# A block with adaptive normalization, a phasor sum and sixteen experts: group 0's rows one unit later, routing tables turned round, and the choice of experts made in parts

## The chip, the cores and the metric

The kernel runs on one core of a Trainium2 chip. The core has TensorE (matrix products), VectorE, ScalarE and GpSimd (elementwise work) and SyncE (here only a queue of transfers). In the profile they are PE, DVE, ACT, POOL and SP; PEld is the loading of weights into TensorE. SBUF is the on-chip memory of 128 partitions, PSUM the memory that TensorE adds its results up in. The metric is the device time of one execution in microseconds.

## The reference

The input x has 4 sequences of 1024 rows with 256 numbers. What is computed, cut to what matters:

```python
mod = silu(c) @ wmod                       # sa, ca, ga, sb, cb, gb for each sequence
h = layernorm(x) * (1 + ca) + sa
k, v = h @ Wk, h @ Wv                      # 16 heads of 64: 1024 channels
pos   = real(cumsum(v * rotor) * conj(rotor)) / sqrt(t)
assoc = real(cumsum(v * conj(key shifted by one row)) * key) / sqrt(t)   # key = exp(10i * k)
x = x + ga * ((pos * g0 + assoc * g1) @ Wo)
h = layernorm(x) * (1 + cb) + sb
probs = softmax(h @ router)                # 16 experts; the two best of each row
# each expert takes its rows in order, up to 320 for each of the two choices
out[row] += weight * (silu(h @ gate_w[e]) * (h @ up_w[e])) @ down_w[e]
x = x + gb * out
```

## The kernel before

The 4096 rows are eight **groups** of 512 (g = 0 to 7, two windows for each of four sequences), and the 1024 channels are eight blocks of 128. A **unit** u (0 to 63) is one group and one channel block, u = 8g + cb. Each engine has its instructions in a fixed order written out by hand, with semaphores between them; nothing is reordered.

In unit u VectorE makes the turns (phases) of unit u + 1 (`turns`, L1116), the products with the position rotors (L1133) and the keys' rotors (L1141, L1142), two pairs of running sums (L1156, L1165) and a product (L1177). TensorE makes the keys for the next unit (`turns_of_keys`, L599), the values (`values`, L608), transposes, and `project_out(u - 4)` (L526), which multiplies the heads of four units ago with Wo and sums over the eight blocks of a group in PSUM. The last of the eight first adds eight matmuls with the matrix `fix` (L523). ScalarE rounds the turns (L851), makes sines and cosines and copies, and GpSimd makes the position probe, adds halves (L1505) and starts a transfer that adds two kinds of heads.

When group g - 1 is projected, `read_heads(g - 1)` on VectorE gates the result and adds x (L1105, then L1109); it stands in the unit with cb = 3 of group g. ScalarE then takes sums (cb = 3), squares (cb = 4) and applies the second normalization (cb = 5, L794 through `ln_apply`); GpSimd makes the reciprocal root between (`rstd`, L1472). TensorE transposes the result at cb = 7. In units 6 to 11 TensorE, besides, builds the matrix `fix` (`transpose_wv`, `even_fix`, L548).

The last group has a shorter way at the end: VectorE adds the last heads (L1276, L1279), reads the projection, normalizes (L1290, L1295), TensorE transposes and makes the router's logits, and ScalarE copies them (L1000).

Then comes the **routing** on VectorE. `logits` holds, for each partition, 32 row tiles (n) of 16 experts (e); 32 tiles of 128 rows are the 4096 rows. For k = 0 and 1 it takes the largest logit over e (L1313), compares (L1315), multiplies with descending expert numbers (L1316), reduces over e (L1317) to find the first match, and writes a one or zero into `choices`, a 2-byte table in the order k, e, n (L1318). Between the two it masks the first choice (L1320). All other tables are in the order n, e. A running sum over `choices` (L1322) and matrix products give ranks (L1331, L1334) and slots (L1342, L1345). Eight **chunks** of four tiles turn slots into a list of rows: GpSimd makes distances (L1560), VectorE writes eight 0/1 tables of 128 x 128 (L1365) and two more (L1369, L1370), ScalarE two, TensorE multiplies (L681).

Last come 79 blocks of 128 gathered rows through the experts, in a pipeline over all engines, and the sum of the two outputs of each row.

## Time and profile before

| | |
|---|---|
| median of three runs | 873.82 us (872.15 to 875.9) |
| the profiled execution | 877.31 us |
| its span | 875.6 us |
| busy in the span: TensorE, VectorE, ScalarE, GpSimd | 703.7, 614.6, 463.7, 596.7 us |
| attention part | from about 20 to 505 us |
| routing and row list | about 505 to 575 us |
| expert blocks, then the sums | about 575 to 833 us, then to the end |

The span runs from the first to the last instruction; the 1.7 us over it lie around the execution. The busy time of the whole span says little here, because the three stages have different limits: it is to be read by stretch. In a timeline row the number in brackets at the end is how long the engine sat idle before it, with what ended the wait.

### The profile page before, as it was taken

The numbers are of one execution on the slowest core, as the hardware profiler recorded it, in microseconds if no ns is written. First come the engines' busy times: TensorE is split into PE (matmuls) and PEld (weight loads), VectorE is DVE, ScalarE is ACT, GpSimd is POOL, SyncE is SP. The second block draws the span as 40 slices with busy tenths as digits, with TensorE's granted clock in tenths as the row PEclk, the third lists the DMA queues.
The fourth block names the chain that finished last, engine by engine and source line by source line (L and its number), as shares of the span: only waits on it lengthen the run. The fifth ranks groups of instructions, "written<-read, shape, count | busy, mean of one in ns | idle before, by whom it ended". The sixth has DMA issues, their size and how long they took to land.

```text
span 875.6 us, 11894 instructions
## 1 busy us (share of the span) xinstructions
PE 703.7 (80%) x2529; PEld 424.1 (48%) x2531; DVE 614.6 (70%) x1080; ACT 463.7 (53%) x1277; POOL 596.7 (68%) x668
## 2 busy tenths in 40 slices
PE   3998898989989799898998730469999999999700
PEld 2344464555545456454564630335666656556400
DVE  2599969998999989999999779932222222222368
ACT  3796656778767778668855211613333333333342
POOL 6677749878878789787887511347777777777700
PEclk9999999999989999999999955569999999999955
DMA  4534335748448475564654579022222222222297
GB/s 144 193 73 96 73 72 114 178 100 238 94 100 230 103 197 117 120 172 94 160 105 97 144 234 348 19 85 85 84 84 84 84 86 88 78 84 85 67 328 253
DMA packets 67615, 113.56 MB, mean 130 GB/s; under 512 B 8880, under 2 KB 46768, under 8 KB 67568
## 3 DMA queue, kind: packets, MB, share of 16 engines
q0 software_dynamic: 16656, 53.75, 27.4%
q1 hardware_dynamic: 48800, 59.27, 19.9%
q8 instruction: 16, 0.26, 0.1%
q10 hardware_dynamic: 2112, 0.01, 0.1%
q14 instruction: 31, 0.25, 0.1%
HBM read 48.66 MB, written 31.33 MB: 91 GB/s over the span
## 4 chain that ended last, share of the span: by engine, by line
PE 41%; DVE 21%; POOL 14%; issue 10%; DMA 9%; ACT 3%; DVEq 1%; SPq 0%; POOLq 0%; ACTq 0%
PE ps L711 16%; PE ps L727 8%; POOL position_heads L1491 6%; DMA position_heads<-egu 6%; PE ps L599 4%; PE ps L608 3%; DVE egu L1156 3%; PE ps L526 3%; POOL egu L1483 3%; POOL head_parts L1505 2%; PE ps L703 2%; PE ps L719 2%; DVE egu L1142 2%; DVE ps L1165 2%; DVE trig L1365 2%
## 5 line engine op out<-in xcount | busy, mean ns | idle before, releaser
L1491 POOL TENSOR_TENSOR position_heads<-egu,rotor_tables 128x1024 f32<-128x1024 f32 x64 | 139.6, 2181 | 59.7 <-DVE egu L1156 56.7
L599 PE MATMUL ps<-egu,attention_weights 128*128 128x512 f32 x256 | 139.1, 670 | 43.5 <-DVE turns L1116 41.8
L711 PE MATMUL ps<-egu,xgT 128*128 x316 | 152.2, 604 | 2.9 <-issue 1.2
L1412 DVE TENSOR_TENSOR head_parts<-head_parts,ps 128x256 f32<-128x256 f32 x79 | 33.3, 421 | 146.5 <-ACT head_parts L1011 146.5
L526 PE MATMUL ps<-attention_weights,head_parts 128*128 128x256 f32 x512 | 125.0, 389 | 4.9 <-POOL head_parts L1505 4.9
L608 PE MATMUL ps<-egu,attention_weights 128*128 128x512 f32 x256 | 126.7, 619 | 0.0
L1011 ACT ACTIVATE head_parts<-ps 128x256 f32<-128x256 f32 x79 | 30.3, 384 | 142.7 <-PE ps L711 142.7
L1505 POOL TENSOR_TENSOR head_parts<-position_heads 128x512 f32<-128x512 f32 x63 | 95.9, 1523 | 14.3 <-DMA position_heads<-egu 14.2
L526 PEld LDWEIGHTS ps<-attention_weights,head_parts 128*128 128x128 f32 x512 | 95.4, 194 | 17.9 <-POOL head_parts L1505 5.3
L1599 POOL DMA_INDIRECT y_scratch<-xr_and_h,row_indices x79 | 79.7, 1009 | 25.4 <-issue 20.6
L599 PEld LDWEIGHTS ps<-egu,attention_weights 128*128 128x128 f32 x256 | 49.6, 205 | 95.4 <-DVE turns L1116 54.4
L1595 POOL DMA_INDIRECT xa<-h_scratch,row_indices x79 | 78.9, 999 | 20.6 <-issue 14.4
L1483 POOL TENSOR_TENSOR egu<-egu,rotor_tables 128x512 f32<-128x512 f32 x64 | 76.8, 1200 | 17.0 <-ACT egu L809 13.1
L608 PEld LDWEIGHTS ps<-egu,attention_weights 128*128 128x128 f32 x256 | 52.7, 206 | 69.7 <-issue 67.6
L727 PE MATMUL ps<-rotor_tables,h2T 128*128 x316 | 81.4, 380 | 0.6 <-ACT h2T L1015 0.6
L1177 DVE TENSOR_TENSOR egu<-ps,trig 128x1024 f32<-128x1024 f32 x64 | 78.3, 1223 | 1.1
L711 PEld LDWEIGHTS ps<-egu,xgT 128*128 128x128 f32 x316 | 54.3, 192 | 45.5 <-issue 45.3
L865 ACT ACTIVATE abs_turns<-turns 128x512 f32<-128x512 f32 x64 | 39.8, 622 | 38.8 <-DVE turns L1116 38.0
L809 ACT ACTIVATE egu<-ps,gate_cols 128x256 f32<-128x256 f32 x64 | 30.3, 474 | 56.2 <-PE ps L608 55.9
L1408 DVE COPY xgT<-ps 128x256 f32<-128x256 f32 x79 | 33.5, 425 | 37.2 <-PE ps L703 37.2
L1499 POOL DMA_DIRECT2D position_heads<-egu x63 | 55.6, 882 | 4.5 <-DVE egu L1177 3.5
L727 PEld LDWEIGHTS ps<-rotor_tables,h2T 128*128 128x128 f32 x316 | 53.9, 190 | 5.2 <-issue 1.1
(209 smaller groups left out, 1339.0 us busy)
## 6 DMA issues: line engine op xcount, KB each, us to landing
position_heads<-egu POOLq DMA_DIRECT2D x63, 512.0 KB, 4.9
y_scratch<-xgT SPq DMA_DIRECT2D x8, 1024.0 KB, 8.1
egu<-y_scratch SPq DMA_DIRECT2D x16, 512.0 KB, 8.3
xa<-in_L_attn_x_dram SPq DMA_DIRECT2D x8, 512.0 KB, 4.0
xr_and_h<-in_L_attn_x_dram SPq DMA_DIRECT2D x8, 512.0 KB, 4.9
x_scratch<-xr_and_h SPq DMA_DIRECT2D x8, 512.0 KB, 3.4
egu<-in_L_ffn_gate_w_dram SPq DMA_DIRECT2D x16, 256.0 KB, 6.2
egu<-in_L_ffn_up_w_dram SPq DMA_DIRECT2D x16, 256.0 KB, 6.4
```

The source lines that it names most:

```text
L526: last = nc.tensor.matmul(ps[:, WO + q // 2, (q % 2) * D:(q % 2 + 1) * D], mixed[:, u % 4, q * P:(q + 1) * P], wo[:, cb, :], start=(cb == ...
L599: last = nc.tensor.matmul(ps[:, U, :], wk[:, k, cb * P:(cb + 1) * P], hT[:, g % 2, k, :], start=(k == 0), stop=(k == KT - 1))
L608: last = nc.tensor.matmul(ps[:, V + u % 2, :], wv[:, k, cb * P:(cb + 1) * P], hT[:, g % 2, k, :], start=(k == 0), stop=(k == KT - 1))
L711: last = nc.tensor.matmul(ps[:, 2 + (s - 1) % 2, :], xgT[:, k, (s - 1) % 4, :], egu_v[:, ds(e, 1), k, :], start=(k == 0), stop=(k == KT - 1))
L727: last = nc.tensor.matmul(ps[:, 6 + (s - 3) % 2, 0:D], hidT[:, k, (s - 3) % 4, :], edn_v[:, ds(e, 1), k, :], start=(k == 0), stop=(k == KT ...
L1177: v.tensor_tensor(heads_a[:, s, :, :].rearrange("p r (par i) -> p r par i", par=2), pair(EA).unsqueeze(2).to_broadcast([P, 2, 2, HW]), tri ...
L1483: gp.tensor_tensor(odd_p[:, s, :, :], v_odd[:, s, :].unsqueeze(1).to_broadcast([P, 2, HW]), tab[:, cb, :, HW:WIN], ALU.mult).then_inc(odd_ ...
L1491: gp.tensor_tensor(heads_p[:, s, :, :].rearrange("p r (par i) -> p r par i", par=2), sums_p[:, s, :, :].unsqueeze(2).to_broadcast([P, 2, 2 ...
L1499: gp.dma_start(heads_p[:, u % 2, :, :], heads_a[:, u % 2, :, :], accum_op=ALU.add).then_inc(kinds_in[u % 2], 16)
L1505: gp.tensor_tensor(mixed[:, u % 4, :], heads_p[:, u % 2, 0, :], heads_p[:, u % 2, 1, :], ALU.add).then_inc(mixed_done, 1)
L1595: gp.indirect_dma_start(out=xg[:, s4, :], out_offset=None, in_=h2_d, in_offset=bass.IndirectOffsetOnAxis(ap=idxc[:, s4, 0:1], axis=0)).the ...
L1599: gp.indirect_dma_start(out=y_d, out_offset=bass.IndirectOffsetOnAxis(ap=idxc[:, s4, 1:2], axis=0), in_=ysb[:, s8, :], in_offset=None).the ...
```

## The change

1. **Group 0's rows one unit later.** For g = 1 `read_heads(0)`, the sums, the squares, `rstd` and the second `ln_apply` stand at cb = 4, 4, 5, 5, 6 in place of 3, 3, 4, 4, 5. The other groups stay.
2. **The fix matmuls of the last group** are a function of their own, put after the loop, ahead of the last four `project_out`.
3. **Tables in the order e, n.** `logits`, `eqt`, `lmask` and `expo` have the row tiles innermost, as `choices` had before. Reductions over experts read through a turned view.
4. **The choice in parts.** A function `choose(k, n0, n1)` does the choice for some tiles. The first choice of tiles 0 to 23 (six groups) stands between the last sum of the attention and the last `read_heads`; the second choice of these and both of tiles 24 to 27 stand after the last group's normalization; the last four tiles come after the last logits.
5. **GpSimd** writes three small tables before the last `rstd`, not after it.
6. **Eight L1365 become two** `tensor_tensor` of 4 x 128 elements, and TensorE waits once for four of its products.

```diff
-        logits = sb("logits", [P, NT, E])
+        logits_e = sb("logits", [P, E, NT])
+        logits = logits_e[:, :, :].rearrange("p e n -> p n e")
...
-        eqt = vf[:, 0:2 * NE].rearrange("p (k n e) -> p k n e", k=2, n=NT)
-        lmask = vf[:, 2 * NE:3 * NE].rearrange("p (n e) -> p n e", n=NT)
+        eqt = vf[:, 0:2 * NE].rearrange("p (k e n) -> p k e n", k=2, n=NT)
+        lmask = vf[:, 2 * NE:3 * NE].rearrange("p (e n) -> p e n", n=NT)
...
+            def project_fix(g):
+
+                for q in range(Q // 2):
+                    for k in range(KT):
+                        nc.tensor.matmul(ps[:, WO, q * D:(q + 1) * D], hT[:, g % 2, k, HW + q * P:HW + (q + 1) * P],
+                                         fix[:, k, :], start=False, stop=False, skip_group_check=True)
...
-                    for q in range(Q // 2):
-                        for k in range(KT):
-                            nc.tensor.matmul(ps[:, WO, q * D:(q + 1) * D], hT[:, g % 2, k, HW + q * P:HW + (q + 1) * P],
-                                             fix[:, k, :], start=False, stop=False, skip_group_check=True)
+                    if g < NG - 1:
+                        project_fix(g)
...
+            project_fix(NG - 1)
             project_out(NU - 4)
...
-                if cb == 3 and g:
+                if cb == (4 if g == 1 else 3) and g:
                     read_heads(g - 1)
...
+            def choose(k, n0, n1):
+
+                src = (logits_e, lmask)[k][:, :, n0:n1]
+                eq, one_hot = eqt[:, k, :, n0:n1], ohe[:, k, :, n0:n1]
+                step_(v.tensor_reduce(m1[:, k, n0:n1], of_tile(src), AX.X, ALU.max))
+                step_(v.tensor_tensor(eq, src, over_e(m1[:, k, n0:n1]), ALU.is_equal))
+                step_(v.tensor_tensor(eq, eq, e16.unsqueeze(2).to_broadcast([P, E, n1 - n0]), ALU.mult))
+                step_(v.tensor_reduce(first[:, n0:n1], of_tile(eq), AX.X, ALU.max))
+                step_(v.tensor_tensor(one_hot, eq, over_e(first[:, n0:n1]), ALU.is_equal))
+                if k == 0:
+                    step_(v.scalar_tensor_tensor(lmask[:, :, n0:n1], one_hot, NEG, src, ALU.mult, ALU.add))
...
+            dve.wait_ge(rt_iota, 2)
+            dve.wait_ge(lg_copied, NG - 2)
+            choose(0, 0, NT - 2 * Q)
 
             read_heads(NG - 1)
...
+            choose(1, 0, NT - 2 * Q)
+            dve.wait_ge(lg_copied, NG - 1)
+            choose(0, NT - 2 * Q, NT - Q)
+            choose(1, NT - 2 * Q, NT - Q)
             dve.wait_ge(rt_iota, 5)
             dve.wait_ge(lg_copied, NG)
             dve.wait_ge(wo_done, NU)
...
+            choose(0, NT - Q, NT)
+            choose(1, NT - Q, NT)
...
-            step_(v.tensor_tensor(eqt, oh, ps[:, A:A + 2, :].rearrange("p k (e n) -> p k n e", n=NT), ALU.mult))
+            step_(v.tensor_tensor(eqt, ohe, ps[:, A:A + 2, :].rearrange("p k (e n) -> p k e n", n=NT), ALU.mult))
...
-            step_(v.tensor_reduce(rsel[:, :, :], eqt, AX.X, ALU.add))
+            step_(v.tensor_reduce(rsel[:, :, :], eqt.rearrange("p k e n -> p k n e"), AX.X, ALU.add))
...
-                for s in range(8):
-                    k, n = s // 4, s % 4
-                    if s == 0 and not isinstance(i, int):
-
-                        dve.wait_ge(map_mm, i - 1)
-                    v.tensor_scalar(pos_hot[:, c, s, :], iota_b, posf[:, k, ds(i * 4 + n, 1)], None,
-                                    ALU.is_equal).then_inc(pos_done, 1)
+                if not isinstance(i, int):
+
+                    dve.wait_ge(map_mm, i - 1)
+                for k in range(2):
+                    v.tensor_tensor(pos_hot[:, c, 4 * k:4 * k + 4, :], iota_b.unsqueeze(1).to_broadcast([P, 4, P]),
+                                    posf[:, k, ds(i * 4, 4)].unsqueeze(2).to_broadcast([P, 4, P]), ALU.is_equal).then_inc(pos_done, 1)
...
-            rstd(var2_done, 1, rs2, sh2, ve2, nm2, NG, rstd2_done)
 
 
             pool.wait_ge(trig_done, NU)
...
             gp.iota(e16, [[-1, E]], base=E, channel_multiplier=0, allow_small_or_imprecise_dtypes=True).then_inc(rt_iota, 1)
+            rstd(var2_done, 1, rs2, sh2, ve2, nm2, NG, rstd2_done)
```

The names in the rows below are the program's buffers: `turns` is the phase table, `ps` is PSUM, `xr_and_h` holds the rows of x, `egu` and `attention_weights` are large buffers in which smaller tables lie.

VectorE around units 11 and 12, before: the two row instructions are the fourth and fifth rows here.

```order
L1165 SCALAR_TENSOR_TENSOR ps<-ps,assoc_carry,egu 128x256 x2
L1177 TENSOR_TENSOR egu<-ps,trig 128x1024
L1116 SCALAR_TENSOR_TENSOR turns<-rounded_turns,ps 128x512
L1105 SCALAR_TENSOR_TENSOR ps<-ps,inv_sqrt_t,mod_rows 128x256 x4
L1109 TENSOR_TENSOR xr_and_h<-ps,xr_and_h 128x256 x4
L1133 SCALAR_TENSOR_TENSOR ps<-ps,gate_cols,rotor_tables 128x512
```

The same place on VectorE after the change (its line numbers are seven higher here):

```order
L1184 TENSOR_TENSOR egu<-ps,trig 128x1024
L1123 SCALAR_TENSOR_TENSOR turns<-rounded_turns,ps 128x512
L1140 SCALAR_TENSOR_TENSOR ps<-ps,gate_cols,rotor_tables 128x512
L1148 SCALAR_TENSOR_TENSOR ps<-ps,gate_cols,trig 128x512
L1149 SCALAR_TENSOR_TENSOR egu<-ps,gate_cols,trig 128x512
L1163 SCALAR_TENSOR_TENSOR egu<-ps,position_carry,egu 128x256 x2
L1172 SCALAR_TENSOR_TENSOR ps<-ps,assoc_carry,egu 128x256 x2
L1184 TENSOR_TENSOR egu<-ps,trig 128x1024
L1123 SCALAR_TENSOR_TENSOR turns<-rounded_turns,ps 128x512
L1112 SCALAR_TENSOR_TENSOR ps<-ps,inv_sqrt_t,mod_rows 128x256 x4
L1116 TENSOR_TENSOR xr_and_h<-ps,xr_and_h 128x256 x4
```

The whole of unit 11 and the turns of unit 13 have moved ahead of the two row instructions.

TensorE at the end of attention, before (L526 is the projection, L534 and L566 are transposes, L523 the fix matmuls):

```order
L534 MATMUL ps<-ident,egu 128x128 x4
L526 MATMUL ps<-attention_weights,head_parts 128x256 x12
L534 MATMUL ps<-ident,egu 128x128 x4
L526 MATMUL ps<-attention_weights,head_parts 128x256 x4
L523 MATMUL ps<-even_fix,egu 128x256 x4
L526 MATMUL ps<-attention_weights,head_parts 128x256 x4
L566 MATMUL ps<-ident,h2T 128x128 x8
```

The same place on TensorE after it:

```order
L539 MATMUL ps<-ident,egu 128x128 x4
L531 MATMUL ps<-attention_weights,head_parts 128x256 x4
L512 MATMUL ps<-even_fix,egu 128x256 x4
L531 MATMUL ps<-attention_weights,head_parts 128x256 x8
L539 MATMUL ps<-ident,egu 128x128 x4
L531 MATMUL ps<-attention_weights,head_parts 128x256 x8
L571 MATMUL ps<-ident,h2T 128x128 x8
```

The fix matmuls have moved ahead of four projections and one set of transposes (each row of this list stands for twice as many passes in the trace).

VectorE at the end of attention, before (L1279 is the last sum of heads, L1295 the end of the normalization, L1313 the first instruction of the routing):

```order
L1279 TENSOR_TENSOR head_parts<-egu 128x512
L1105 SCALAR_TENSOR_TENSOR ps<-ps,inv_sqrt_t,mod_rows 128x256 x4
...
L1295 SCALAR_TENSOR_TENSOR position_heads<-position_heads,rstd,mod_rows 128x256 x4
L1313 TENSOR_REDUCE top_logit<-logits 128x32
L1315 TENSOR_TENSOR attention_weights<-logits,top_logit 128x512
L1316 TENSOR_TENSOR attention_weights<-attention_weights,abs_turns 128x512
```

VectorE there after the change:

```order
L1310 TENSOR_TENSOR head_parts<-egu 128x512
L1296 TENSOR_REDUCE top_logit<-logits 128x24
L1297 TENSOR_TENSOR attention_weights<-logits,top_logit 128x16x24
L1298 TENSOR_TENSOR attention_weights<-attention_weights,abs_turns 128x16x24
L1299 TENSOR_REDUCE first_index<-attention_weights 128x24
L1300 TENSOR_TENSOR choices<-attention_weights,first_index 128x16x24
L1302 SCALAR_TENSOR_TENSOR attention_weights<-choices,logits 128x16x24
L1112 SCALAR_TENSOR_TENSOR ps<-ps,inv_sqrt_t,mod_rows 128x256 x4
...
L1329 SCALAR_TENSOR_TENSOR position_heads<-position_heads,rstd,mod_rows 128x256 x4
L1296 TENSOR_REDUCE top_logit<-attention_weights 128x24
```

Six instructions now stand ahead of the row instructions, and after the normalization come 5 + 11 more for the first 28 tiles and 11 for the last four.

## Rows read from the trace of the kernel before

**Rows 1.** Busy time by stretch: span, PE, PEld, DVE, ACT, POOL, PEclk, DMA.

```profile
420.00:480.00 60.00, 54.34 (x185) 32.41 (x185) 58.21 (x91) 39.58 (x112) 49.07 (x38) 0.97 0.53 121
540.00:575.00 35.00, 9.84 (x64) 6.91 (x64) 33.55 (x103) 16.54 (x25) 14.40 (x22) 0.50 0.30 93
575.00:830.00 255.00, 246.37 (x948) 148.48 (x948) 70.42 (x162) 82.58 (x237) 188.09 (x317) 0.99 0.27 83
```

**Rows 2.** Timeline, units 11 and 12: start, length, engine, line, idle before.

```profile
116.52 0.68 DVE L1116 SCALAR_TENSOR_TENSOR turns<-rounded_turns,ps 128x512 f32<-128x512 f32 x1
117.13 2.06 ACT L794 ACTIVATE xa<-xa,shift,rstd 128x256 f32<-128x256 f32 x4
124.78 1.88 PE L599 MATMUL ps<-egu,attention_weights 128*128 128x512 f32 x4
124.98 1.67 DVE L1105 SCALAR_TENSOR_TENSOR ps<-ps,inv_sqrt_t,mod_rows 128x256 f32<-128x256 f32 x4 [7.79 <-PE ps L526]
126.70 0.60 ACT L851 ACTIVATE rounded_turns<-ps 128x512 f32<-128x512 f32 x1 [5.59 <-PE ps L599]
127.88 0.75 DVE L1133 SCALAR_TENSOR_TENSOR ps<-ps,gate_cols,rotor_tables 128x512 f32<-128x512 f32 x1
133.71 0.68 DVE L1116 SCALAR_TENSOR_TENSOR turns<-rounded_turns,ps 128x512 f32<-128x512 f32 x1
134.30 0.75 DVE L1133 SCALAR_TENSOR_TENSOR ps<-ps,gate_cols,rotor_tables 128x512 f32<-128x512 f32 x1
```

**Rows 3.** Timeline, end of attention.

```profile
494.22 3.50 PE L526 MATMUL ps<-attention_weights,head_parts 128*128 128x256 f32 x8 [4.87 <-POOL head_parts L1505]
...
498.82 0.69 DVE L1279 TENSOR_TENSOR head_parts<-egu 128x512 f32<-128x512 f32 x1
...
499.73 1.89 PE L523 MATMUL ps<-even_fix,egu 128*128 128x256 f32 x8
...
501.45 1.89 PE L526 MATMUL ps<-attention_weights,head_parts 128*128 128x256 f32 x8
...
503.38 1.67 DVE L1105 SCALAR_TENSOR_TENSOR ps<-ps,inv_sqrt_t,mod_rows 128x256 f32<-128x256 f32 x4 [3.87 <-PE ps L526]
```

**Rows 4.** Timeline, routing: normalization's end, last logits, first and last steps.

```profile
510.23 1.67 DVE L1295 SCALAR_TENSOR_TENSOR position_heads<-position_heads,rstd,mod_rows 128x256 f32<-128x256 f32 x4
...
517.65 0.22 ACT L1000 ACTIVATE logits<-ps 128x64 f32<-128x64 f32 x1 [3.69 <-PE ps L661]
...
517.96 0.69 DVE L1313 TENSOR_REDUCE top_logit<-logits 128x32 f32<-128x512 f32 x1 [6.05 <-issue]
...
529.62 2.29 DVE L1322 TENSOR_TENSOR_SCAN rounded_turns<-choices,xa 128x1024 bf16<-128x1024 bf16 x1
...
542.01 0.22 DVE L1347 TENSOR_TENSOR far_if_dropped<-far_if_dropped,ranks 128x64 f32<-128x64 f32 x1
```

**Rows 5.** Groups by line and shape, DVE: busy us, mean ns of one, idle.

```profile
L1318 DVE TENSOR_TENSOR choices<-attention_weights,first_index 128x512 bf16<-128x512 f32 x2 | 4.8, 2380 | 0.1
L1369 DVE SCALAR_TENSOR_TENSOR xr_and_h<-head_parts,row_ids_of_tiles 128x316 bf16<-128x316 f32 x8 | 3.8, 480 | 0.0
L1342 DVE TENSOR_TENSOR attention_weights<-choices,slot_offsets 128x1024 f32<-128x1024 bf16 x1 | 1.9, 1864 | 0.0
L1317 DVE TENSOR_REDUCE first_index<-attention_weights 128x32 f32<-128x512 f32 x2 | 1.4, 686 | 0.1
L1334 DVE TENSOR_REDUCE ranks<-attention_weights 128x64 f32<-128x1024 f32 x1 | 1.2, 1211 | 0.0
L1320 DVE SCALAR_TENSOR_TENSOR attention_weights<-choices,logits 128x512 f32<-128x512 bf16 x1 | 1.0, 1014 | 0.0
```

**Rows 6.** Timeline, VectorE in the last two chunks.

```profile
562.80 2.37 DVE L1365 TENSOR_SCALAR trig<-abs_turns,pos_f 128x128 bf16<-128x128 bf16 x8
565.89 1.38 DVE L1365 TENSOR_SCALAR trig<-abs_turns,pos_f 128x128 bf16<-128x128 bf16 x8
```

**Rows 7.** One line's instructions: min/median/max ns, first and last start us.

```profile
L1365 DVE TENSOR_SCALAR trig<-abs_turns,pos_f x64: 241/244/1237, 544.4 to 567.0; 128x128 bf16<-128x128 bf16 x64
```

More of the change, by code:

```diff
@@ L679, in map_chunk @@
                 for s in range(8):
-                    wait(pe, pos_done, i * 8 + s + 1)
+                    if s % 4 == 0:
+                        wait(pe, pos_done, i * 2 + s // 4 + 1)
                     last = nc.tensor.matmul(ps[:, MISC, 0:2 * NBLK], pos_hot[:, c, s, :], hot[:, c, s // 4, s % 4, :, :],
@@ L984, in _ @@
                     ln_apply(xa, xa, rs1, sh1, rstd1_done, 2 * (g + 2), xn_done)
-                if cb == 3 and g:
+                if cb == (4 if g == 1 else 3) and g:
                     sums_of_x2(g - 1)
-                if cb == 4 and g:
+                if cb == (5 if g == 1 else 4) and g:
                     squares_of_x2(g - 1)
-                if cb == 5 and g:
+                if cb == (6 if g == 1 else 5) and g:
                     ln_apply(xn2, xr, rs2, sh2, rstd2_done, 2 * g, h2n_done)
@@ L1258, in _ @@
                     table_angle(m)
-                if cb == 3 and g:
+                if cb == (4 if g == 1 else 3) and g:
                     read_heads(g - 1)
@@ L1271, in _, with step_, over_e, of_tile @@
                     dve.wait_ge(modr_done, 4)
+            chain[0] = 0
+            def step_(ins):
+                link(ins, rt)
+            def over_e(ap):
+                return ap.unsqueeze(1).to_broadcast([P, E, ap.shape[-1]])
+            def of_tile(ap):
+                return ap.rearrange("p e n -> p n e")
+            def choose(k, n0, n1):
[8 more added lines that the diff above has]
+                    step_(v.scalar_tensor_tensor(lmask[:, :, n0:n1], one_hot, NEG, src, ALU.mult, ALU.add))
             u = NU - 1
@@ L1309, in _ @@
             dve.wait_ge(wo_done, NU)
[L1310 to L1321 removed]
+            choose(0, NT - Q, NT)
+            choose(1, NT - Q, NT)
             v.tensor_tensor_scan(cum.rearrange("p k e n -> p (k e n)"), oh_flat[:, 1:1 + 2 * NE], segm, 0.0,
                                  ALU.add, ALU.mult).then_inc(rt_count, 1)
[L1324 removed]
+            step_(v.tensor_tensor(expo, logits_e[:, :, :], over_e(m1[:, 0, :]), ALU.subtract))
             v.tensor_tensor(m1[:, 1, :], m1[:, 1, :], m1[:, 0, :], ALU.subtract).then_inc(rt_exp_in, 1)
@@ L1397, in _ @@
             step_(v.tensor_scalar(keep[:, :, :], rsel[:, :, :], float(CAP), None, ALU.is_lt))
-            step_(v.tensor_reduce(zsum[:, :], expo, AX.X, ALU.add))
+            step_(v.tensor_reduce(zsum[:, :], of_tile(expo), AX.X, ALU.add))
             step_(v.reciprocal(wgt[:, 0, :], zsum[:, :]))
@@ L1529, in _ @@
                     rstd(var1a_done, g + 1, rs1, sh1, ve1, nm1, g + 2, rstd1_done)
-                if cb == 4 and g:
+                if cb == (5 if g == 1 else 4) and g:
                     rstd(var2a_done, g, rs2, sh2, ve2, nm2, g, rstd2_done)
-            rstd(var2_done, 1, rs2, sh2, ve2, nm2, NG, rstd2_done)
             pool.wait_ge(trig_done, NU)
```

24 lines of the change are left out of this document (3 added, 21 removed).

## The prediction

> **What bounds the kernel now.** I read the busy time by stretch first, then the chain of waits, then the timeline where the chain changes engine. In the attention part VectorE is the engine with no room: 58.2 of 60 us busy in the stretch shown, against 54.3 for TensorE and 49.1 for GpSimd [rows 1]. Between attention and the expert blocks VectorE is alone on the path (33.6 of 35 us, TensorE at half clock with nothing that matters). From 575 us TensorE is busy 246 of 255 us. The change touches nothing there, so that part is a constant tail, and whatever is won earlier reaches the end whole. The weight loads that run beside the routing are issued at the end of attention, not by the routing, and the blocks begin late enough for them. So the question is only how many microseconds VectorE's path loses, at four places. Times below are of the profiled execution (877.31 us, span 875.6 us), which is 3.5 us above the median of 873.82; I take the differences over to the median.
>
> **1. The rows of group 0, one unit later.** In unit 11 VectorE stands 7.79 us before it may read the projection of group 0, because TensorE first built the fix matrix in the same unit. Meanwhile unit 11's own products lie behind that wait on VectorE's queue, though their inputs are there (the last L599 group has long ended, TensorE's row at 124.78 is already unit 12) [rows 2]. After the change unit 11's work comes first. It takes from the products to the next turns 133.71 - 127.88 = 5.83 us. Starting at about 117.25 it ends at 123.1. The next thing, the turns of unit 13, needs TensorE's keys, which still stand behind the projection: they start at 124.78, ScalarE has rounded them at 126.70 + 0.60 = 127.3. So a new wait of 4.2 us takes the place of 7.8. Then turns 0.6 and the rows 127.88 - 124.98 = 2.9: the products of unit 12 start at 130.8, where they stood at 134.30. That is 3.5 us. TensorE's next projection, which starts the sum in the same bank anew, waits for the rows until 130.8 and delays the keys behind it to about 132.6; rounded at 135.2 they are due at 130.8 + 5.8 = 136.6. What is late next: the second normalization of group 0 is one unit later too, and its L794 pass on ScalarE (2.06 us by the like row at 117.13) now stands just before TensorE's transposes of unit 15. TensorE waits there some 2.7 us; I follow it through keys, rounding and copy, with a unit of 6.4 us, and find the products of unit 16 about 0.4 us late. SyncE waits for the same pass before it loads the next x rows, zeroes and fetches weights; the first of these is read in unit 19, four units or 25 us later, and costs nothing. Term: -3.1, bounds 0 (the gap filled by TensorE and ScalarE) and -3.6.
>
> **2. The end of attention.** Two edits meet. The eight fix matmuls leave the path: they start at 499.73 and the projection behind them at 501.45, so 1.72 us; in their new place TensorE stood idle 4.87 us (the row at 494.22), which hides them. VectorE's L1105, now at 503.38, could start at 503.38 - 1.72 = 501.66 [rows 3]. But VectorE now puts the first choice for 24 row tiles, six instructions on 384 elements, between its last sum and L1105. Their price: a 512-element operation takes 0.686, a 1024-element one 1.211, so 1.03 ns an element and 0.16 us fixed [rows 5]; 384 elements in order cost 0.56, and 0.03 between two. Two of the six are reductions over experts, which in the new layout step 32 words from element to element. No row has a 4-byte read of this kind. The nearest are 2-byte reads that step: 512 elements in 1.014, 1024 in 1.864 [rows 5], both 1.67 ns an element, 1.6 times the plain rate. I take that: 0.80 each. Sum 4 x 0.59 + 2 x 0.83 = 4.0; from 499.53 to 503.55. So L1105 starts 0.2 us later than before: the cover of 3.87 us is used up and the gain of the fix matmuls goes to waste. Bounds of the place: -0.3 (reductions at plain rate) and +2.2 (4.34 ns an element, the rate of the stepping 2-byte write in L1318, 2.38 us). The move of the reciprocal root on GpSimd behind three small writes costs nothing, since GpSimd waits for VectorE then.
>
> The skill speaks against this layout. The Trainium skill, "Vector Engine (DVE) Microarchitecture Reference", section 5.2, has a port at full rate only where at least two adjacent 4-byte words follow one another, and gives 1.73 ns per column for one source that hops and about 2.5 for a step of 24 words on both sources. The rows at 1.67 ns agree with the first; by 2.5 the saving below would be some 4 us smaller, about 865.6, an estimate from that page.
>
> **3. Choosing the experts.** Before, VectorE waits for the last logits until 517.96 and then works to 529.62: 11.66 us in eleven instructions, two of them 2.38 us each [rows 4, 5]. After, L1295 ends at 511.9 + 0.2. Second choice for 24 tiles: 3 x 0.59 + 2 x 0.83 = 3.4. Both choices for four more tiles: 11 instructions of 64 elements, which cost 0.22 and 0.25 to 0.26 with the step to the next (row at 542.01): 2.9. VectorE is ready at 518.4, the logits of the last group at 518.2: nothing to wait for. Then 11 more small ones, 2.9: the scan starts at 521.25 in place of 529.62. Term, with the 0.2 of place 2 inside: -8.4. ScalarE's copy of the logits now writes with steps; its 0.22 us can grow by about 0.1, and only the last of them counts.
>
> **4. Behind the choice.** The two products with the choices (L1331 and L1342) read them in order: 1.86 becomes 1.22, -1.3 together. The two reductions over experts behind them (L1334 and L1345) now step: 1.21 becomes 1.87 at the rate taken, +1.3. Sum 0; bounds -1.3 and +5.5. The reduction L1398 lies beside the first gathers and is free.
>
> **5. The position maps, eight chunks.** A chunk lasts 565.89 - 562.80 = 3.09 us and VectorE is never idle in it. Its eight L1365 take 2.37 us, but 1.38 in the last chunk, where GpSimd no longer runs beside them: one of the eight is held for 1.24 us, about the length of GpSimd's own operation [rows 6, 7]. Two operations of 512 elements cost 2 x 0.61 = 1.22 back to back where eight cost 1.30. GpSimd's operation still shuts VectorE out for the same microsecond. So -0.08 a chunk, -0.5; bounds -0.6 and +1.0 (GpSimd's little spare operation, too, is then kept waiting by the longer ones).
>
> **Sum:** -3.1 - 8.4 + 0 - 0.5 = -12.0 us. The profiled run would be 865.3, the median 861.8.
>
> **The rivals.**
> (a) The stepping reductions run at the plain rate. Then place 2 gives -0.3, the scan starts at 520.5 (-9.1), place 4 -1.3: -14.0, 859.8. For it: every row of a reduction is at plain rate; against it: each stepping access in the trace costs.
> (b) A 4-byte step costs more than 1.67 ns; take halfway to the write's 4.34, 3.0. Then a reduction of 384 takes 1.31: L1105 starts 1.2 us late, the second choice is ready at 520.8 and the scan at 524.0 (-5.6); the two of 1024 take 3.23, so place 4 is +2.7. Sum -3.1 - 5.6 + 2.7 - 0.5 = -6.5: 867.3. For it: 4-byte steps are as wide as 128 bytes here, against 64 in the rows; against it: the two kinds of read in the rows agree to the hundredth. At 4.34 itself -3.1 - 2.7 + 5.5 - 0.5 = -0.8: 873.0, no change. The microarchitecture page of the Trainium skill would lead to (b) if its small-step figure held.
> (c) The gap in unit 11 is only moved: TensorE, behind by its wait for the rows of group 0 before it may start the next projection and then for the normalization, hands it back to VectorE within group 1. Then term 1 is 0 and the sum -8.9: 864.9. For it: VectorE still waits 4.2 us. Against it: TensorE has 5.7 us in 60 to spare [rows 1], and the wait that goes was all before one instruction.
> (d) Slower than before: what made L1318 slow is not the stepping write but a two-source operation that turns 4-byte numbers into 2-byte ones. Then the sixteen L1365 successors cost 2.38 instead of 0.61. Against 1.30 that is +3.4 a chunk, +27 in all, and the choices win only 5: +19, 893. It decides from about 1.3 us each. Against it: L1369 writes 2-byte results from 4-byte ones, 316 elements in 0.48, the plain rate [rows 5].
>
> **How the numbers follow.** The forecast 0.48, (a) 0.18, (b) 0.15 and its extreme 0.03, (c) 0.12, (d) 0.03, something unseen 0.01. Likeliest time 861.8. Forecast, (a), (c) and (b) up to its halfway price run from 859.8 to 867.3; the scatter of the medians (the three runs lie 3.7 us apart) adds about 1.5 below, and above only what (b) leaves out: 858.3 to 867.5. Within 0.5% (4.4 us, about what a measurement of this kernel can tell from no change) lie only the extreme of (b) and a mixture of (b) and (c): 0.04. Slower 0.03, faster 0.93.
>
> **What the profile would show.** One wait of about 4 us before the turns of unit 13 and none of 7.8 before L1105's successor; the products of unit 12 3.5 us earlier and the next groups shifted by 3. No wait before the last group's rows, and they start within 0.5 us of 503.4 less the shift. The reductions at 0.80 for 384 elements and 1.87 for 1024: plain 0.56 and 1.22 means (a), 1.1 and above means (b). No wait for the last logits, and about 3 us from them to the scan. A chunk of about 3.0 us. I am wrong if the small operations cost more than 0.26 with their waits (22 of them lie on the path), if a chunk grows, or if the shift of group 0 is gone by group 2.

## The result and the profile after

| | before | after |
|---|---|---|
| median, seven runs each | 875.9 us (872.15 to 881.04) | 866.96 us (861.35 to 868.72) |
| the profiled execution, its span | 877.31, 875.6 us | 865.69, 864.0 us |
| ratio of the times | | 0.9893 (95%: 0.9869 to 0.9917), which is 9.4 us (7.3 to 11.5); the medians differ by 8.9 |

The time lies in the range; it is 5.2 us above the forecast of 861.8. Of these, 2.1 us are the median of before, higher in this comparison than the 873.82 that the forecast started from; 3.1 us are missing gain. The two profiled executions differ by 11.6 us, but 2.5 of that is not the change: the products of unit 10, ahead of everything that was moved, start at 110.69 us before and at 108.16 after. So positions below are counted from unit 10, and the change is worth 9.1 us in this pair.

**The first place.** VectorE's timeline in units 11 to 16 after the change, its rows with a wait (start, length, engine, line, idle before), as an answer to [rows 2]:

```profile
124.81 0.69 DVE L1123 SCALAR_TENSOR_TENSOR turns<-rounded_turns,ps 128x512 f32<-128x512 f32 x1 [4.05 <-ACT rounded_turns L858]
...
128.31 0.75 DVE L1140 SCALAR_TENSOR_TENSOR ps<-ps,gate_cols,rotor_tables 128x512 f32<-128x512 f32 x1
...
134.51 0.69 DVE L1123 SCALAR_TENSOR_TENSOR turns<-rounded_turns,ps 128x512 f32<-128x512 f32 x1 [0.30 <-ACT rounded_turns L858]
136.20 0.76 DVE L1140 SCALAR_TENSOR_TENSOR ps<-ps,gate_cols,rotor_tables 128x512 f32<-128x512 f32 x1 [1.00 <-ACT egu L816]
...
155.57 0.69 DVE L1123 SCALAR_TENSOR_TENSOR turns<-rounded_turns,ps 128x512 f32<-128x512 f32 x1 [0.61 <-ACT rounded_turns L858]
157.27 0.76 DVE L1140 SCALAR_TENSOR_TENSOR ps<-ps,gate_cols,rotor_tables 128x512 f32<-128x512 f32 x1 [1.00 <-ACT egu L816]
```

The wait of 7.79 has become one of 4.05, as forecast, and the products of unit 12 (128.31) are 3.46 us earlier. Then two pairs of new waits give it back: 0.30 + 1.00 before unit 13, 0.61 + 1.00 before unit 16. TensorE's timeline there and the busy time by stretch (span, PE, PEld, DVE, ACT, POOL, PEclk, DMA) say why:

```profile
128.44 3.41 PE L531 MATMUL ps<-attention_weights,head_parts 128*128 128x256 f32 x8 [2.15 <-DVE xr_and_h L1116]
...
149.15 0.93 PE L539 MATMUL ps<-ident,egu 128*128 128x128 f32 x4 [2.62 <-ACT egu L801]
149.87 3.32 PE L531 MATMUL ps<-attention_weights,head_parts 128*128 128x256 f32 x8
```

```profile
128.00:132.00 4.00, 3.56 (x9) 2.90 (x10) 4.00 (x8) 0.68 (x2) 2.00 (x3) 0.61 0.79 159
...
149.10:153.00 3.90, 3.85 (x12) 3.30 (x13) 3.90 (x8) 2.47 (x5) 3.22 (x4) 0.56 0.55 160
```

After each of two waits, 2.15 and 2.62 us, the granted clock averages 0.61 and 0.56, most of the stretch at the 1.2 GHz level, and a projection (L531) that takes 1.89 us at the 2.4 GHz level takes 3.41 and 3.32. The keys behind it come late. Counted from unit 10 and against before, the products start earlier by 3.46 us in unit 12, 1.99 in units 13 to 15, 0.19 in unit 16, 0.09 in units 20 to 28.

The sign stood in the trace of before, in a row that I had not used. TensorE's timeline before, unit 12:

```profile
134.44 2.78 PE L599 MATMUL ps<-egu,attention_weights 128*128 128x512 f32 x4 [3.90 <-DVE turns L1116]
```

Four keys' matmuls take 2.78 us after a wait of 3.90, and 1.88 in the row at 124.78 [rows 2]. VectorE was not held up by it there.

**The end of attention**, as an answer to [rows 3]. First TensorE, then VectorE:

```profile
483.89 1.89 PE L512 MATMUL ps<-even_fix,egu 128*128 128x256 f32 x8
485.62 1.89 PE L531 MATMUL ps<-attention_weights,head_parts 128*128 128x256 f32 x8
490.47 3.62 PE L531 MATMUL ps<-attention_weights,head_parts 128*128 128x256 f32 x8 [2.96 <-POOL head_parts L1524]
...
495.07 0.69 DVE L1310 TENSOR_TENSOR head_parts<-egu 128x512 f32<-128x512 f32 x1
...
495.68 0.82 DVE L1296 TENSOR_REDUCE top_logit<-logits 128x24 f32<-128x384 f32 x1
496.53 0.56 DVE L1297 TENSOR_TENSOR attention_weights<-logits,top_logit 128x384 f32<-128x384 f32 x1
...
499.75 1.67 DVE L1112 SCALAR_TENSOR_TENSOR ps<-ps,inv_sqrt_t,mod_rows 128x256 f32<-128x256 f32 x4
```

From L1310 to L1112 nothing waits: 4.68 us, against 4.56 in before. The fix matmuls (L512) end ahead of a wait of 2.96 us of TensorE, which hides them. Counted from the products of unit 63, L1112 starts 0.18 us later than before; 0.2 was forecast. That count moves by itself: in the other kernels with this part as changed L1112 starts from 0.19 us earlier to 0.02 later, and in those with it as before from 0.07 earlier to 0.19 later. Steadier is the distance from the last sum of heads: 4.68 or 4.69 us in six kernels as changed, 4.56 to 4.74 in four as before. The stepping reduction costs 0.82 us, the operation in order 0.56.

**The routing**, as an answer to [rows 4]:

```profile
508.25 0.80 DVE L1296 TENSOR_REDUCE top_logit<-attention_weights 128x24 f32<-128x384 f32 x1
...
514.02 0.28 ACT L1007 ACTIVATE logits<-ps 128x64 f32<-128x64 f32 x1 [3.68 <-PE ps L667]
...
514.69 0.26 DVE L1296 TENSOR_REDUCE top_logit<-logits 128x4 f32<-128x64 f32 x1
...
517.67 2.29 DVE L1342 TENSOR_TENSOR_SCAN rounded_turns<-choices,xa 128x1024 bf16<-128x1024 bf16 x1
```

The wait of 6.05 us for the last logits is gone: they are there at 514.30, VectorE comes to them at 514.69. The scan starts 8.14 us earlier against unit 63 (8.4 forecast; 8.3 to 8.5 in five of the kernels below).

Groups by line and shape, VectorE (busy us, mean ns of one, idle), as an answer to [rows 5]:

```profile
L1299 DVE TENSOR_REDUCE first_index<-attention_weights 128x24 f32<-128x384 f32 x2 | 1.6, 808 | 0.1
L1354 DVE TENSOR_REDUCE ranks<-attention_weights 128x64 f32<-128x1024 f32 x1 | 1.9, 1856 | 0.0
L1351 DVE TENSOR_TENSOR attention_weights<-choices,ps 128x1024 f32<-128x1024 bf16 x1 | 1.2, 1214 | 0.0
L1388 DVE SCALAR_TENSOR_TENSOR xr_and_h<-head_parts,row_ids_of_tiles 128x316 bf16<-128x316 f32 x8 | 10.1, 1264 | 0.0
L1384 DVE TENSOR_TENSOR trig<-abs_turns,pos_f 128x512 bf16<-128x512 bf16 x16 | 11.2, 740 | 0.0
```

The products got cheaper (1.86 to 1.21) by as much as the reductions got dearer (1.21 to 1.86). L1388, which is L1369 of before, went from 480 ns to 1264. The timeline of one chunk after, as an answer to [rows 6]:

```profile
538.44 1.28 DVE L1384 TENSOR_TENSOR trig<-abs_turns,pos_f 128x512 bf16<-128x512 bf16 x2
...
538.67 0.50 POOL L1578 TENSOR_TENSOR spare<-one 128x1 f32<-128x1 f32 x1 [0.89 <-DVE xr_and_h L1389]
539.13 1.69 POOL L1579 TENSOR_TENSOR head_parts<-abs_turns,blk_f 128x632 f32<-128x632 f32 x1
539.65 1.52 DVE L1388 SCALAR_TENSOR_TENSOR xr_and_h<-head_parts,row_ids_of_tiles 128x316 bf16<-128x316 f32 x1
...
541.09 0.48 DVE L1389 SCALAR_TENSOR_TENSOR xr_and_h<-head_parts,row_ids_of_tiles 128x316 bf16<-128x316 f32 x1
541.49 0.68 DVE L1384 TENSOR_TENSOR trig<-abs_turns,pos_f 128x512 bf16<-128x512 bf16 x1
```

A chunk is 541.49 - 538.44 = 3.05 us, from 3.09. The microsecond for which VectorE is shut out has moved from one of the eight small operations to L1388 (in six of the eight chunks; in the first it meets L1384, in the last nothing).

### The profile page after: what moved, and what is told of

Same layout as the page of the kernel before. It is cut to its first block, busy times and chain, and to the rows that moved or that the text cites. A ratio compares the mean times of both kernels' runs of the same rounds, so it can differ in the third digit from the quotient of the medians.

```text
span 864.0 us, 11801 instructions
## 1 busy us (share of the span) xinstructions
PE 702.5 (81%) x2530; PEld 425.7 (49%) x2531; DVE 615.3 (71%) x1054; ACT 463.8 (54%) x1277; POOL 603.1 (70%) x668
## 4 chain that ended last, share of the span: by engine, by line
PE 45%; DVE 19%; POOL 12%; issue 10%; DMA 7%; ACT 4%; DVEq 1%; SPq 0%; POOLq 0%; ACTq 0%
PE ps L718 17%; PE ps L734 8%; PE ps L604 6%; DMA position_heads<-egu 5%; POOL position_heads L1510 5%; PE ps L613 5%; PE ps L531 4%; DVE egu L1163 2%; DVE ps L1172 2%; PE ps L710 2%; POOL egu L1502 2%; PE ps L726 2%; POOL head_parts L1524 2%; DVE egu L1149 2%; DVE ps L1148 1%
## 5 line engine op out<-in xcount | busy, mean ns | idle before, releaser
L604 PE MATMUL ps<-egu,attention_weights 128*128 128x512 f32 x256 | 134.9, 653 | 38.2 <-DVE turns L1123 36.5
L531 PE MATMUL ps<-attention_weights,head_parts 128*128 128x256 f32 x512 | 128.6, 397 | 5.1 <-POOL head_parts L1524 3.0
L613 PE MATMUL ps<-egu,attention_weights 128*128 128x512 f32 x256 | 124.0, 608 | 0.0
L531 PEld LDWEIGHTS ps<-attention_weights,head_parts 128*128 128x128 f32 x512 | 97.5, 198 | 19.2 <-POOL head_parts L1524 3.4
```

Of the source, the lines that this page charges most:

```text
L531: last = nc.tensor.matmul(ps[:, WO + q // 2, (q % 2) * D:(q % 2 + 1) * D], mixed[:, u % 4, q * P:(q + 1) * P], wo[:, cb, :], start=(cb == ...
L604: last = nc.tensor.matmul(ps[:, U, :], wk[:, k, cb * P:(cb + 1) * P], hT[:, g % 2, k, :], start=(k == 0), stop=(k == KT - 1))
L613: last = nc.tensor.matmul(ps[:, V + u % 2, :], wv[:, k, cb * P:(cb + 1) * P], hT[:, g % 2, k, :], start=(k == 0), stop=(k == KT - 1))
```

## The experiments

The question left by the traces: is the first term lost to TensorE's waits alone, or to the lowered clock behind them, and is the rest the routing? A short word for a sum below: "gain at unit n" is how much earlier than before the products of that unit start, counted from unit 10.

**Group 0 one unit later, alone.**

```diff
-                if cb == 3 and g:
+                if cb == (4 if g == 1 else 3) and g:
                     read_heads(g - 1)
```

and the same for the four other steps of part 1, in the kernel before.

> The kernel before with part 1 alone (group 0's rows and its second normalization one unit later). Theory G (the gain is given back, as the trace of the changed kernel suggests): the products of unit 12 start 3.5 us earlier against unit 10 than in the kernel before; then VectorE waits 0.3 us before the turns of unit 14 and 1.0 before the products of unit 13, and 0.6 and 1.0 again at unit 16, so that from unit 16 on 0.0 to 0.5 us are left; time against before within 1 us. Theory P (the prediction's own term): 3.1 us are kept from unit 16 on.

Measured: 874.37 us (10 runs; before 875.23), ratio 0.9993 (0.9973 to 1.0014). The gains are those of the changed kernel to the hundredth: 3.46 at unit 12, 1.99 at 13, 0.19 at 16, 0.09 at 28. Part 1 alone is worth no time that can be told from none, and it loses its gain without help from the other parts.

**Everything but part 1.** The changed kernel with `cb == 3`, 3, 4, 4, 5 for all groups.

> The changed kernel with part 1 undone. Theory G: the same time as the changed kernel (within 1 us), so all of the gain, 8 to 9 us against before, is the routing's: L1105's successor starts 0.2 us after the end of the first choice as before, the scan 8.1 to 8.4 us earlier against the last products of attention. Theory P: 3.1 us slower than the changed kernel, that is 6 us faster than before.

Measured: 867.76 us (4 runs), ratio 0.9913 (0.9881 to 0.9944), 7.6 us. Against unit 63 the scan starts 8.48 us earlier than before and the sums of rows behind the last chunk 8.87. Its median is 0.8 us above the changed kernel's, where it would stand 3.1 above it if part 1 had kept its term (the two come from different sets of runs, whose medians of before differ by 0.7). The routing and the row list are the gain.

**The tables turned round, nothing else.** The choice in one piece at its old place, eight small maps, fix matmuls at their old place.

```diff
-            choose(0, 0, NT - 2 * Q)
             read_heads(NG - 1)
...
-            choose(1, 0, NT - 2 * Q)
...
-            choose(0, NT - Q, NT)
-            choose(1, NT - Q, NT)
+            choose(0, 0, NT)
+            choose(1, 0, NT)
```

> The kernel before with the tables in the order e, n and nothing else (choice of all 32 tiles in one piece after the last logits, eight instructions per map, rows of group 0 at their old place). From the rates 1.03 and 1.67 ns an element: the choice takes 4 x 1.04 + 7 x 0.72 = 9.2 us in place of 11.66, the two products with the choices 1.22 in place of 1.86, the two reductions behind them 1.87 in place of 1.21: 2.5 us in all before the position maps. The rival, that the layout is what gives most of the gain, wants over 5 us.

Measured: 873.62 us (10 runs), ratio 0.9982 (0.9962 to 1.0002). VectorE's timeline of this kernel, first and last step of the choice:

```profile
516.71 1.01 DVE L1293 TENSOR_REDUCE top_logit<-logits 128x32 f32<-128x512 f32 x1 [6.10 <-issue]
...
525.97 2.29 DVE L1331 TENSOR_TENSOR_SCAN rounded_turns<-choices,xa 128x1024 bf16<-128x1024 bf16 x1
```

The choice takes 9.26 us in place of 11.66: a reduction costs 1.01 instead of 0.69, the write to `choices` 0.69 instead of 2.38. Behind it nothing changes (against unit 63 the scan is 2.21 us earlier and the sums of rows 2.21; 2.5 was expected). So of the 8.1 us by which the changed kernel's scan is earlier the layout gives 2.2, and the rest, some six, is left for the choice made in parts. That is a difference between kernels: no run has the parts without the layout, nor GpSimd's earlier tables (part 5) alone.

**TensorE's two waits covered.** The changed kernel, in which TensorE makes the keys of unit 14 before it waits for group 0's rows, and in unit 15 projects before it waits for group 0's normalization.

```diff
-                if u + 1 < NU:
+                if u + 1 < NU and u != CB + 5:
                     turns_of_keys(u + 1)
                 values(u)
...
+                if u == 2 * CB - 1:
+                    project_out(u - LAG)
                 transpose_bank(u)
-                if u >= LAG:
+                if u == CB + 4:
+                    turns_of_keys(u + 2)
+                if u >= LAG and u != 2 * CB - 1:
                     project_out(u - LAG)
```

> The changed kernel with TensorE's order altered at two places of group 1: the keys of unit 14 before the projection of unit 8 (which waits for group 0's rows), and the projection of unit 11 before the transposes in unit 15 (which wait for group 0's normalization). Theory G, that TensorE's two waits and the slow matmuls behind them give the 3.5 us back: VectorE's waits of 0.3 + 1.0 at units 13 and 14 and 0.6 + 1.0 at unit 16 go, and the products of unit 16 stand 3.3 us or more earlier against unit 10 than in the kernel before; 3 us faster than the changed kernel. Rival W, that VectorE waits there for something else: both waits stay.

Measured: 864.18 us (4 runs), ratio 0.9882 (0.9853 to 0.9911). TensorE's timeline of this kernel, the same two places:

```profile
128.82 2.00 PE L531 MATMUL ps<-attention_weights,head_parts 128*128 128x256 f32 x8 [0.43 <-DVE xr_and_h L1120]
...
148.05 0.63 PE L539 MATMUL ps<-ident,egu 128*128 128x128 f32 x4 [0.90 <-ACT egu L805]
```

The waits are 0.43 and 0.90, the projection takes 2.00, VectorE waits nowhere from the products of unit 12 to unit 16, and the gain stays: 3.47 at unit 12, 3.47 at 16, 3.49 at 28, 3.46 at 63. Its median is 2.8 us under the changed kernel's, but against before the two ratios are 0.9882 and 0.9893, 1.0 us apart, and their intervals overlap. So the 3 us of device time that I expected are not shown; what shows 3.4 us, at units 16 to 28, is the trace.

**The wait filled instead of covered.** This tells the two readings apart: if the wait itself delays the keys, filling it changes nothing; if the clock does, filling helps. The kernel before with part 1, and the four transposes of unit 12, which stand just ahead of the wait, made five times over. The order stays as it is.

```diff
-            def transposes(src, k, done):
-                for q in range(Q):
+            def transposes(src, k, done, times=1):
+                for q in [q for _ in range(times) for q in range(Q)]:
...
-                        transposes(xa, what[2], tp1_done)
+                        transposes(xa, what[2], tp1_done, 5 if u == CB + 4 else 1)
```

> The kernel before with part 1, and in unit 12 TensorE makes the four transposes five times over, the same values into the same place, before it signals them (1.7 us more of work), so that it does not stand idle for the 2.15 us before the projection of unit 8. Theory C (the clock): what makes the projection take 3.4 us in place of 1.9 is the lowered clock after the idle time; without the idle time it takes 1.9, VectorE's waits of 0.30 and 1.00 us at units 13 and 14 go, and the products of unit 13 stand 3.5 us earlier against unit 10 than in the kernel before (2.0 in the run with part 1 alone). Rival W (the wait itself makes TensorE late, at whatever clock): the two waits stay. The second loss, at unit 16, stays in both.

Measured: one run, 873.77 us. TensorE's timeline and the busy time by stretch of this kernel:

```profile
126.14 2.35 PE L534 MATMUL ps<-ident,xa 128*128 128x128 f32 x20
128.89 1.99 PE L526 MATMUL ps<-attention_weights,head_parts 128*128 128x256 f32 x8 [0.40 <-DVE xr_and_h L1109]
...
148.12 0.63 PE L534 MATMUL ps<-ident,egu 128*128 128x128 f32 x4 [2.62 <-ACT egu L794]
148.58 1.89 PE L526 MATMUL ps<-attention_weights,head_parts 128*128 128x256 f32 x8
```

```profile
129.00:133.00 4.00, 4.00 (x14) 2.60 (x15) 4.00 (x7) 0.67 (x2) 2.01 (x2) 1.00 0.94 206
145.50:148.10 2.60, 0.00 (x0) 0.01 (x1) 2.56 (x5) 2.44 (x5) 2.60 (x2) 1.00 0.15 27
148.10:152.00 3.90, 3.88 (x16) 2.77 (x17) 3.90 (x7) 2.47 (x5) 3.18 (x4) 1.00 0.60 165
```

With useless work in the wait the projection starts as late as ever, yet the clock stays at 1.00, it takes 1.99 us and the gain at unit 13 is 3.47 in place of 1.99. The wait is over at the same time and only the clock differs: it is the clock. The second place went against what I had written: I expected that loss to stay. The wait of 2.62 us is there, TensorE does nothing in it, and still the clock stays at 1.00 behind it; the projection takes 1.89 and only 0.1 us is lost (gain 3.36 at unit 16). The gain is 3.26 at unit 28. The whole run was little faster all the same, since in later groups 2.1 us went again (gain 1.19 at unit 63; what takes such gains is under "What was not expected of the hardware").

**Each wait covered alone.** In the changed kernel, first only the move of `turns_of_keys`, then only the move of `project_out`, as in the diff of the kernel with both.

> The changed kernel with only the keys of unit 14 put before the projection of unit 8. The 1.5 us at unit 13 come back (products of unit 13 3.5 us earlier against unit 10 than in the kernel before). Unit 15 decides between two readings of the second loss. Reading H: the wait for the normalization (2.6 us) is only harmful with the lowered clock behind it, and after a first wait that has gone the clock stays up, as in the run with the wait filled: 0.1 to 0.4 us lost at unit 16. Reading I: that wait costs 1.8 us by itself: 1.7 us left at unit 16.

> The changed kernel with only the projection of unit 11 put before the transposes of unit 15. The 1.5 us at unit 13 stay lost (0.30 and 1.00 waits as in the changed kernel, 2.0 us kept), and nothing more is lost at unit 16 (2.0 us kept from there on), whether or not the clock falls in unit 15, since the projection now fills the wait.

Measured, one run each: 864.69 us with the first wait covered, 863.75 with the second (before, one run, 876.65). TensorE's timelines, the first kernel, then the second:

```profile
150.20 0.63 PE L539 MATMUL ps<-ident,egu 128*128 128x128 f32 x4 [2.62 <-ACT egu L803]
150.66 1.89 PE L531 MATMUL ps<-attention_weights,head_parts 128*128 128x256 f32 x8
```

```profile
130.45 3.27 PE L531 MATMUL ps<-attention_weights,head_parts 128*128 128x256 f32 x8 [2.15 <-DVE xr_and_h L1118]
...
151.16 0.63 PE L539 MATMUL ps<-ident,egu 128*128 128x128 f32 x4 [0.90 <-ACT egu L803]
```

With the first covered the wait of 2.62 us is untouched and costs 0.1 us again: gains 3.46 at unit 12, 3.46 at 13, 3.36 at 16, 3.26 at 28. With the second covered the first loss comes as before (1.99 at unit 13) and nothing is lost at 16 (1.99). So the wait of 2.62 us does not cost 1.8 us by itself, which rules out reading I: it was dear in all four programs with both waits bare (the projection behind it takes 3.30 to 3.58 us), and not in the two whose first wait was filled or covered (1.89). That the first wait, 18 us earlier, decides about the second is not shown by this. These are six traces of one execution each, and at other places the clock falls in one execution and not in another though TensorE's waits before are the same (last section).

**Two steps of the choice earlier still.** The kernel with both waits covered; the first reduction and comparison of the choice for 24 tiles go ahead of VectorE's wait for the last position heads.

```diff
+            dve.wait_ge(lg_copied, NG - 2)
+            choose(0, 0, NT - 2 * Q, others=False)
             u = NU - 1
             dve.wait_ge(fpos_done, NU)
...
-            choose(0, 0, NT - 2 * Q)
+            choose(0, 0, NT - 2 * Q, first_two=False)
```

> The run with TensorE's order altered, and besides the first two of the six instructions of the first choice (0.82 + 0.56 us, they don't need GpSimd's table) ahead of VectorE's wait for the last position heads (2.1 to 2.4 us). Theory: they vanish in that wait; the last rows start 1.4 us earlier against the products of unit 63 (against the kernel before: -1.5), and everything behind moves with them: 1.4 us faster than the run with TensorE's order altered alone, about 862.8. Rival, that TensorE's last projection is then the later one: only 0.9 us or less of the 1.4 arrives.

Measured: 862.69 us (6 runs, 857.69 to 865.23), ratio 0.9863 (0.9835 to 0.9892): the lowest median of all kernels here, clearly under before, not separated from the changed kernel by the intervals. VectorE's timeline of it:

```profile
485.06 0.81 DVE L1301 TENSOR_REDUCE top_logit<-logits 128x24 f32<-128x384 f32 x1
485.90 1.72 DVE L1302 TENSOR_TENSOR attention_weights<-logits,top_logit 128x384 f32<-128x384 f32 x1
487.65 2.17 DVE L1316 TENSOR_TENSOR egu<-egu,position_heads 128x1024 f32<-128x1024 f32 x1
```

The last rows start 1.32 us earlier against unit 63 than in before, and 0.19 us earlier without this edit: 1.13 of the 1.4 us that I had counted. L1302 takes 1.72 instead of 0.56; GpSimd's operation on the position heads runs from 485.03 to 487.20. The reduction L1301, with one input in SBUF, runs beside the same operation in its usual 0.81. The Trainium skill ("SBUF — State Buffer", "SBUF: two separate sides") states that a VectorE operation with two SBUF inputs and a GpSimd one that reads SBUF shut each other out for the whole instruction. These rows agree, L1302 ending 0.42 us after GpSimd's operation, and so do L1388's above: it begins at 539.65 and ends at 541.17, 0.35 us after GpSimd's distances.

**Eight small maps again.** The changed kernel with the eight `tensor_scalar` of before.

> The changed kernel with the eight tensor_scalar per chunk back. If GpSimd's operation shuts VectorE out for one microsecond a chunk whatever VectorE runs (the prediction's reading), a chunk takes 3.08 in place of 3.05 us, from the end of pos_f to the start of the row sums 0.4 us more, and again one of the eight takes 1.24 while L1388's successor takes 0.48. Rival, that two longer operations hold GpSimd up and that this costs something: less than 3.05.

Measured: one run, 866.89 us. The prediction's reading holds: a chunk is 3.09 us, one of the eight maps takes 1.24 again and L1388 0.48; from the end of the slots to the sums of rows this kernel needs 0.03 us more than before, the changed kernel 0.38 less. The two large maps are worth 0.4 us, which only the trace can show.

**The fix matmuls at their old place**, in the changed kernel.

```diff
-                    if g < NG - 1:
-                        project_fix(g)
+                    project_fix(g)
...
-            project_fix(NG - 1)
```

> The changed kernel with the last group's fix matmuls back at their old place (1.72 us of TensorE on the way to the last projection). By the prediction's step 2 the first choice covers them: the projection is ready 0.2 us before the choice ends, so the last rows start at the same place (within 0.2 us against the products of unit 63). Rival, that moving them is worth its 1.72 us: the last rows start 1.7 us later.

Measured: one run, 865.26 us. TensorE's and VectorE's timelines of it:

```profile
496.25 1.89 PE L512 MATMUL ps<-even_fix,egu 128*128 128x256 f32 x8
497.98 1.89 PE L530 MATMUL ps<-attention_weights,head_parts 128*128 128x256 f32 x8
...
499.96 1.67 DVE L1110 SCALAR_TENSOR_TENSOR ps<-ps,inv_sqrt_t,mod_rows 128x256 f32<-128x256 f32 x4 [0.16 <-PE ps L530]
```

VectorE waits 0.16 us for them there, because the choice covers the rest, and from the last sum of heads to the last rows it is 4.80 us in place of 4.68. Part 2 of the change is worth 0.1 us beside part 4.

## Why the prediction was right, and where it was not

**What bounds the kernel.** Right. VectorE is busy 56.3 of 60 us in the attention stretch and 33.6 of 35 in the routing, and 247.8 of 255 us in the expert blocks are TensorE's. What was won ahead of them reached the end nearly whole: the sums of rows start 12.3 us earlier (569.58 to 557.26), the end comes 11.6 earlier. The time lies in the range because the range took in rival (c), not because all four terms held: of the 12.0 us forecast one term of 3.1 failed.

**Place 1, -3.1: wrong, about -0.1.** Its first half held: a wait of 4.05 for the 4.2 forecast, the products of unit 12 3.46 us earlier for 3.5. The step that failed is "delays the keys behind it to about 132.6; rounded at 135.2 they are due at 130.8 + 5.8 = 136.6". It has TensorE come out of its wait at the 2.4 GHz level. It fell to the other (the granted clock averages 0.61 over the next stretch), the projection took 3.41 instead of 1.89, and the keys, in place of having 1.4 us to spare, were late by 0.30 us for the turns; the products then waited 1.00 more for the copy of the values, and 1.47 us of the gain went. The same in unit 15: the prediction followed the wait of 2.7 us (2.62) and found 0.4 us late; with the lowered clock 1.80 went, without it 0.1. The row that gave the price, 2.78 us for keys' matmuls after a wait of 3.90, was in the trace.

**Rival (c)**, "the gap is only moved", is thus what happened, for a reason that it named only in half: TensorE's spare time of 5.7 us in 60 would have carried both waits, and did in the kernels where the clock stayed up. It gave 864.9, a gain of 8.9 us against the start; the medians here differ by 8.9. That the two agree to the tenth is luck, with an interval of 7.3 to 11.5 us. Its chance of 0.12 was too low, since the argument against it left the clock out.

**Place 2, +0.2: right** (+0.12 from the last sum of heads; the +0.18 from unit 63 lies within what that count wanders), with the reductions at 0.82 and 0.80 for the 0.80 taken. That rules out (a) and (b). Of the fix matmuls the prediction said that their gain goes to waste; putting them back costs 0.1.

**Place 3, -8.4: right** (-8.14). The 22 small operations cost 0.22 to 0.26 as taken. ScalarE's stepping copy grew from 0.22 to 0.28 us and delays nobody, since VectorE comes 0.4 us after it.

**Place 4, 0: right**, 0.01. **Place 5, -0.5: right in size** (-0.38; eight times the -0.08 of its own working would have been -0.6, and a chunk gained 0.04), and right that GpSimd still shuts VectorE out for a microsecond, though at another instruction than before. **(d)** did not occur: two L1384 take 1.28 us together, not 4.8.

**The rate of a stepping source.** The runs show (1.86 - 0.16) / 1024 = 1.66 ns an element, at a step of 32 words. The Trainium skill ("Vector Engine (DVE) Microarchitecture Reference", section 5.2) has 1.73 ns per column for one source that hops, and these runs agree. Its 2.5 ns is for small steps on both sources or on the output; the prediction held it against these reductions, which have one source and write in order, so no run here tests it.

The sum by what was measured is -0.1 - 8.1 + 0 - 0.4 = -8.6 us, where the medians differ by 8.9. The profiled pair's 9.1, start left out, is 1.3 by unit 63 (more than the 0.1 of part 1; see the second point of the last section), 8.5 from there to the sums of rows, less 0.7 behind them.

## What to carry to other kernels

When a change makes TensorE wait, even with time to spare, price the work behind the wait at the lowered clock too: look in the trace for a group of matmuls that follows a like wait, and compare it with the same group elsewhere. If the two prices decide, put work that is ready ahead of the wait rather than behind it. Count a gain from a point ahead of the change, and follow it unit by unit, since a gain of 3 us can be gone 4 units later while the change looks right where it was made. Work of VectorE put into a wait is not always free: beside an operation of GpSimd, one of VectorE with two inputs in SBUF took 1.72 us in place of 0.56, while a reduction with one input kept its 0.81. And follow the gain in more than one kernel or execution, since later groups can add or take 1.6 us at a time.

## What was not expected of the hardware

- Whether a wait of TensorE lowers its clock did not depend on that wait alone. The same 2.62 us in unit 15 was followed by a granted clock of 0.56 in the changed kernel and of 1.00 where the wait of 2.15 us, 18 us earlier, was covered or filled.
- The clock also falls or stays from one execution to the next, where the program and TensorE's waits are alike. Such a place comes three times, in groups 2, 4 and 6, always with waits of 3.73 and 0.65 us on TensorE before it. VectorE at its products of unit 55 with TensorE's projection before them, in the changed kernel and then in before:

```profile
421.84 3.23 PE L531 MATMUL ps<-attention_weights,head_parts 128*128 128x256 f32 x8
429.58 0.76 DVE L1140 SCALAR_TENSOR_TENSOR ps<-ps,gate_cols,rotor_tables 128x512 f32<-128x512 f32 x1 [1.00 <-ACT egu L816]
```

```profile
427.72 1.97 PE L526 MATMUL ps<-attention_weights,head_parts 128*128 128x256 f32 x8
433.77 0.76 DVE L1133 SCALAR_TENSOR_TENSOR ps<-ps,gate_cols,rotor_tables 128x512 f32<-128x512 f32 x1 [0.45 <-ACT egu L809]
```

  The granted clock over 4 us there is 0.57 and 1.00. With the lowered clock VectorE waits 1.04 us before the turns and 1.00 before the products, without it only 0.45 before the products: 1.59 us. At unit 39 it is the other way round, lowered in before and not in the changed kernel. The twelve traces of this case hold 36 such places (units 23, 39 and 55); the clock was lowered at 23 of them, and VectorE lost the 1.59 us at these 23 and at no other. That is most of why gains wander in later groups: 0.09 at unit 28, 3.33 at 48 and 1.28 at 63 in the changed kernel, 0.09 and 0.14 with part 1 alone, 3.49 at unit 20 and 6.77 at 63 in the kernel with the early steps of the choice. What decides at which of them the clock falls was not tried. A part of the scatter of the medians may be this; only one execution of each kernel has a trace.
- GpSimd's and VectorE's operations held each other in both directions. With VectorE's maps longer, GpSimd's spare operation took 0.50 us instead of 0.23 and its distances 1.69 instead of 1.25, while the chunk stayed at 3.05 to 3.09.
